# A graph network with routed feed-forwards: first norm folded into the message weights, and gates spread at full height

## The diff under test

- The first norm is not applied to x. Its mean is taken out by a centring matrix that is multiplied into the message weights (`Wc`), and its scale becomes one number for each token (`rstd`, computed on 128 x 11 values) that VectorE applies when it reads the messages from PSUM, together with the bias. The messages are all made ahead of the first sum.
- The router's bias is added by VectorE when it reads the logits, in place of one matmul for each tile.
- The three ScalarE steps of the first reciprocal are tasks of their own (`sq`, `ln`, `inv`) and stand at other places between other work. Places in the other tables move by one or two positions.
- In every remaining norm, one of three VectorE steps is done before the last ScalarE step is needed.
- `sel16`, `GT0`, `GT1`, `b2x` and the mixed selectors have 128 rows, of which those from 16 on are zero, and the gate matmuls and the b2 matmuls read all 128.
- The split of W1 is done in halves, and the small product of the attention weights moves into the first feed-forward.

```diff
-            for c in range(C):
-                ln_var(0, c)
-            pe.wait_ge(s["wts0_in"], 64)
-            def messages(c):
-                at(pe, "ln_z", c + 1)
-                for i, t in enumerate(tiles(c)):
-                    o = B_MSG[c][:, i * P:(i + 1) * P]
-                    nc.tensor.matmul(o, zT[:, t * P:(t + 1) * P], Wl0[:, :], start=True, stop=False)
-                    mm = nc.tensor.matmul(o, one[0:1, 0:1].to_broadcast([1, P]), rowW[0:1, 0:P], start=False, stop=True)
-                mm.then_inc(s["msg_ps"], 1)
...
+                nc.tensor.matmul(B_CENTER[c][:, 0:width(c)], cmat[:, :], xT[:, cols(c)], start=True, stop=True).then_inc(s["center_ps"], 1)
+            pe.wait_ge(s["wts0_in"], 32)
+            nc.tensor.matmul(B_SIDE[:, 0:P], cmat[:, :], Wl0[:, :], start=True, stop=True)
+            nc.tensor.matmul(B_SIDE[:, P:2 * P], one[0:1, 0:1].to_broadcast([1, P]), rowW[0:1, 0:P], start=True, stop=True).then_inc(s["wc0_ps"], 1)
+
+            def messages(c):
+                for i, t in enumerate(tiles(c)):
+                    mm = nc.tensor.matmul(B_MSG[c][0:rows(t), i * P:(i + 1) * P], xT[:, t * P:t * P + rows(t)], Wc[:, :], start=True, stop=True)
+                mm.then_inc(s["msg_ps"], 1)
+
             for c in range(C):
+                pe.wait_ge(s["square_set"], c + 1)
+                for t in tiles(c):
+                    mm = nc.tensor.matmul(B_ROWS[:, t:t + 1], squares[:, t * P:(t + 1) * P], meanw[:, 0:1], start=True, stop=True)
+            mm.then_inc(s["rows_ps"], 1)
+            pe.wait_ge(s["wc0_set"], 2)
             messages(0)
+            messages(1)
+            messages(2)
             sums(0)
-            messages(1)
             sums(1)
-            messages(2)
...
+                dve.wait_ge(s["msg_ps"], c + 1)
+                dve.wait_ge(s["rows_dve"], 2)
+                for i, t in enumerate(tiles(c)):
+                    r = rows(t)
+                    ins = nc.vector.scalar_tensor_tensor(out=msg[0:r, t, :], in0=B_MSG[c][0:r, i * P:(i + 1) * P], scalar=rstd[0:r, 0, t:t + 1],
+                                                         in1=Bb[0:r, :], op0=ALU.mult, op1=ALU.add)
+                ins.then_inc(s["msg_set"], 1)
...
-                    mm = nc.tensor.matmul(o, zT[:, t * P:(t + 1) * P], (Wg, rw)[l][:, :], start=True, stop=(l == 1))
-                    if l == 0:
-                        mm = nc.tensor.matmul(o, one[0:1, 0:1].to_broadcast([1, P]), rowW[0:1, P:P + E], start=False, stop=True)
+                    mm = nc.tensor.matmul(o, zT[:, t * P:(t + 1) * P], (Wg, rw)[l][:, :], start=True, stop=True)
...
-                    nc.tensor.matmul(B_GATE[q // M0 % 2][:, 0:w], sel16[:, e:e + 1].to_broadcast([16, P]), GT0[:, c % 2, 0:w],
+                    nc.tensor.matmul(B_GATE[q // M0 % 2][:, 0:w], sel16[:, e:e + 1].to_broadcast([P, P]), GT0[:, c % 2, 0:w],
...
-                        select = sel16[:, HT_EXPERTS[m][0]:HT_EXPERTS[m][0] + 1].to_broadcast([16, P])
+                        select = sel16[:, HT_EXPERTS[m][0]:HT_EXPERTS[m][0] + 1].to_broadcast([P, P])
...
+                at(dve, "ln_y0", n + 1)
+                nc.vector.scalar_tensor_tensor(out=xc, in0=xc, scalar=-0.5, in1=y, op0=ALU.mult, op1=ALU.mult).then_inc(s["ln_step"], 1)
                 at(dve, "ln_y2", n + 1)
                 nc.vector.scalar_tensor_tensor(out=v, in0=ln_bank(l, c)[:, 0:w], scalar=1.0e-5, in1=v, op0=ALU.add,
                                                op1=ALU.mult).then_inc(s["ln_step"], 1)
-                at(dve, "ln_step", 2 * n + 1)
-                nc.vector.scalar_tensor_tensor(out=v, in0=v, scalar=3.0, in1=y, op0=ALU.subtract, op1=ALU.mult).then_inc(s["ln_step"], 1)
                 at(dve, "ln_step", 2 * n + 2)
```

More of the change, by code:

```diff
@@ L103 @@
[L103 to L106, removed]
@@ L110 @@
 DVE0 = {
-    0: [("sign", 8), ("cut", 7), ("mult", 8)], 1: [("step", 8)], 2: [("sign", 9), ("mult", 9)], 3: [("step", 9), ("cut", 8)],
-    4: [("sign", 10), ("mult", 10)], 5: [("step", 10), ("cut", 9)], 6: [("sign", 11), ("mult", 11), ("step", 11)], 7: [("cut", 10)],
+    0: [("sign", 8), ("cut", 7), ("mult", 8)], 1: [("step", 8), ("sign", 9)], 2: [("v",), ("mult", 9)], 3: [("step", 9), ("cut", 8)],
+    4: [("sign", 10), ("mult", 10), ("step", 10)], 5: [("cut", 9)], 6: [("sign", 11), ("mult", 11), ("step", 11)], 7: [("cut", 10)],
@@ L130 @@
 MAIN_PE = {
[L131 to L134, removed]
@@ L135 @@
-    (4, 10): [("logits", 3)], (6, 4): [("gates", 1, 1)], (6, 6): [("turn", 3), ("mid", 1, 1)], (7, 5): [("mean", 3, 1)], (7, 8): [("var", 3, 1)],
-    (8, 4): [("logits", 4)]}
+    (0, 0): [("spread", 3)], (0, 1): [("spread", 4)], (0, 2): [("spread", 5)], (0, 3): [("turned", 1)], (0, 4): [("spread", 6), ("gates", 0, 1)],
+    (0, 5): [("spread", 7)], (0, 6): [("spread", 8)], (0, 7): [("turned", 2)], (0, 9): [("mid", 0, 1)], (1, 7): [("gates", 0, 2)],
+    (1, 10): [("mid", 0, 2)], (2, 1): [("turned", 3)], (2, 9): [("turned", 4)], (2, 10): [("turned", 5), ("gates", 1, 0)], (3, 3): [("mid", 1, 0)],
@@ L137 @@
+    (3, 10): [("turned", 6)], (4, 0): [("turned", 7)], (4, 4): [("turned", 8), ("mean", 3, 0)], (4, 7): [("var", 3, 0)], (4, 10): [("logits", 3)],
+    (6, 4): [("gates", 1, 1)], (6, 6): [("turn", 3), ("mid", 1, 1)], (7, 4): [("mean", 3, 1)], (7, 8): [("var", 3, 1)], (8, 5): [("logits", 4)]}
 MAIN_DVE = {
-    (0, 1): [("blend", 0, 0)], (0, 4): [("add", 0, 0)], (1, 1): [("mid", 0, 1)], (1, 4): [("blend", 0, 1)], (1, 6): [("add", 0, 1)],
-    (1, 7): [("top", 1)], (1, 10): [("share", 1)], (2, 1): [("rest", 1, 0)], (2, 2): [("rest", 1, 1)], (2, 3): [("mid", 0, 2)],
+    (0, 0): [("blend", 0, 0)], (0, 4): [("add", 0, 0)], (1, 0): [("mid", 0, 1)], (1, 4): [("blend", 0, 1)], (1, 6): [("add", 0, 1)],
@@ L204, in build @@
         tiny = sb("tiny", [P, 1])
-        rowW = sb("rowW", [1, P + 2 * E])
+        rowW = sb("rowW", [1, P])
+        cmat = sb("cmat", [P, P])
+        gate_bias = sb("gate_bias", [P, 2, E])
+        rstd = sb("rstd", [P, 3, T])
         gru_b = sb("gru_b", [P, 2, 2, 3])
@@ L333, in ln_bank @@
         def ln_bank(l, c):
-            return B_H[c] if l == 0 else B_SIDE
+            return B_SIDE
         def ln_buffers(l, c):
             w = width(c)
-            if (l, c) == (0, C - 1):
-                return [ln_last[:, i, 0:w] for i in range(3)]
             n = LN_AT[l, c]
@@ L443, in _ @@
                 half, pair = divmod(e, E // 2)
-                sp.dma_start(stage[:, e % 2, :], (w1_d, w3_d)[half][:, w13_part(pair)]).then_inc(s[f"w13_in{e}"], 16)
+                sp.dma_start(stage[:, e % 2, :], (w1_d, w3_d)[half][:, w13_part(pair)]).then_inc(s[f"w13_in{e % 2}"], 16)
                 if e == 1:
@@ L462, in _ @@
         def _(pool):
-            raw = [(ident[:, :], 0.0), (sel6[:, :], 0.0), (sel16f[:, :], 0.0), (tri[:, :, :], 1.0), (one[:, :], 1.0),
+            raw = [(ident[:, :], 0.0), (sel6[:, :], 0.0), (sel16f[:, :], 0.0), (tri[:, :, :], 1.0), (one[:, :], 1.0), (zero[:, :], 0.0),
                    (meanw[:, :], 1.0 / P), (eps[:, :], 1.0e-5), (above[:, :], ABOVE), (tiny[:, :], 1.0e-19)]
@@ L615, in side @@
                 kind = task[0]
-                if kind == "rec":
-                    reciprocal(task[1])
+                if kind == "sq":
+                    rec_square(task[1])
+                elif kind == "ln":
+                    rec_log(task[1])
+                elif kind == "inv":
+                    rec_first(task[1])
                 elif kind == "arg":
@@ L635, in side, with square_first, rows_log @@
                     head_products(task[1])
-            def message(c):
-                at(act, "msg_ps", c + 1)
-                k = len(tiles(c))
-                nc.scalar.copy(msg[:, c * 4:c * 4 + k, :], B_MSG[c][:, 0:k * P]).then_inc(s["msg_set"], 1)
+            def square_first(c):
+                act.wait_ge(s["center_ps"], c + 1)
+                nc.scalar.activation(squares[:, cols(c)], B_CENTER[c][:, 0:width(c)], ACT.Square).then_inc(s["square_set"], 1)
+            def rows_log():
+                act.wait_ge(s["rows_ps"], 1)
+                nc.scalar.activation(rstd[:, 0, :], B_ROWS[:, 0:T], ACT.Ln, bias=eps[:, 0:1]).then_inc(s["rows_act"], 1)
@@ L642, in _, with rows_y0, rows_y2 @@
+            def rows_y0():
+                act.wait_ge(s["rows_act"], 1)
+                nc.scalar.activation(rstd[:, 1, :], rstd[:, 0, :], ACT.Exp, scale=-0.5).then_inc(s["rows_act"], 1)
+            def rows_y2():
+                act.wait_ge(s["rows_act"], 2)
+                nc.scalar.activation(rstd[:, 2, :], rstd[:, 1, :], ACT.Square).then_inc(s["rows_act"], 1)
             act.preload_act_table_set("natural_log_exp_and_others")
             act.wait_ge(s["const_set"], CONSTS)
-            ln_square(0, 0)
@@ L645, in _ @@
-            reciprocal(0)
-            ln_square(0, 1)
-            ln_square(0, 2)
-            reciprocal(1)
-            ln_rsqrt(0, 0)
-            reciprocal(2)
-            ln_rsqrt(0, 1)
```

(138 more changed lines are left out.)

146 lines of the change are left out of this document (83 added, 63 removed).

## The computation

```python
def layernorm(x): return (x - mean(x)) / sqrt(var(x) + 1e-5)

def gnn0(z, dist, W, B):                      # layer 0
    sens = exp(-(1/dist - 1)**2 / 0.5)
    return where(dist < 1.0, sens, 0) @ (z @ W + B)

def ffn0(z):                                  # 8 experts, top 2, hidden 256
    combine = softmax of the top 2 of (z @ Wg + bg + bias)
    y = relu(z @ W1[e] + b1[e]) @ W2[e] + b2[e]
    return sum_e combine[:, e] * y

def gnn1(h, adj):                             # two GRU cells, three attention heads over adj
    ...
def ffn1(z):                                  # 8 experts, top 2, hidden 341
    y = (silu(z @ w1[e].T) * (z @ w3[e].T)) @ w2[e].T
    return sum_e gates[:, e] * y

x = x + gnn0(layernorm(x), adj)
x = x + ffn0(layernorm(x))
x = x + gnn1(layernorm(x), adj)
x = x + ffn1(layernorm(x))
```

## Baseline

| | |
|---|---|
| median of 3 runs | 608.89 us |
| the profiled execution | 606.3 us, span 604.6 us |
| TensorE matmul busy | 532.3 us (88%), 1913 instructions |
| VectorE busy | 393.5 us (65%), 713 |
| ScalarE busy | 279.2 us (46%), 450 |
| GpSimd busy | 117.0 us (19%), 176 |
| chain that ended last | PE 63%, DVE 16%, ACT 13%, issue 6% |

### Profiler output for the unedited kernel

The page is one execution under the profiler, slowest core; times in us unless marked ns, Lnnn a source line. Parts: engine busy times, 40 slices in busy tenths (PEclk is TensorE's granted clock), DMA queues, the critical chain, the costliest instruction groups (busy, mean ns, idle before and its releaser), DMA issues.

```text
span 604.6 us, 6230 instructions
## 1 busy us (share of the span) xinstructions
PE 532.3 (88%) x1913; PEld 310.7 (51%) x1913; DVE 393.5 (65%) x713; ACT 279.2 (46%) x450; POOL 117.0 (19%) x176
## 2 busy tenths in 40 slices
PE   4396598978799998999899997998879899999997
PEld 2252343534355554546444343445555577677886
DVE  3986788758367643247748958778856755555554
ACT  5996688478575522041421212111337444444443
POOL 2000000000010000000000049730103445444544
PEclk9577599979799999889999998999969999999999
DMA  9950000000000010000000014100000000000000
GB/s 295 291 142 0 2 0 0 1 0 1 1 1 0 2 47 1 0 2 1 1 0 1 26 37 119 51 27 1 1 4 0 1 1 1 17 1 1 20 0 12
DMA packets 12791, 16.74 MB, mean 28 GB/s; under 512 B 1723, under 2 KB 8126, under 8 KB 12754
## 3 DMA queue, kind: packets, MB, share of 16 engines
q1 hardware_dynamic: 12754, 16.29, 8.8%
HBM read 15.59 MB, written 0.69 MB: 27 GB/s over the span
## 4 chain that ended last, share of the span: by engine, by line
PE 63%; DVE 16%; ACT 13%; issue 6%; POOL 1%; POOLq 0%; DVEq 0%; ACTq 0%
PE bank L836 8%; PE bank L1164 8%; PE bank L838 7%; PE bank L837 7%; PE bank L994 4%; PE bank L963 4%; PE bank L865 3%; PE bank L1112 3%; DVE pr_ring L1717 2%; PE bank L1268 2%; PE bank L1153 2%; PE bank L1081 2%; PE bank L1082 2%; ACT y_units L576 2%; PE bank L845 2%
## 5 line engine op out<-in xcount | busy, mean ns | idle before, releaser
L1164 PE MATMUL bank<-pr_ring,hW 128*128 128x512 f32 (+3 forms) x198 | 94.0, 560 | 7.8 <-DVE pr_ring L1717 7.1
L1717 DVE SCALAR_TENSOR_TENSOR pr_ring<-adjT,regR,bank 128x512 f32<-128x512 f32 (+3 forms) x99 | 64.5, 679 | 26.7 <-PE bank L1153 25.4
L1828 DVE TENSOR_TENSOR adjT<-adjT,bank 128x512 f32<-128x512 f32 (+1 forms) x66 | 41.2, 624 | 58.6 <-PE bank L1268 37.6
L816 ACT ACTIVATE adjT<-bank 128x512 f32<-128x512 f32 (+1 forms) x66 | 36.2, 548 | 68.0 <-PE bank L838 68.0
L836 PE MATMUL bank<-z3hi,w13hi 128*128 128x512 f32 (+4 forms) x132 | 51.6, 391 | 5.5 <-DVE pr_ring L1832 2.6
L1164 PEld LDWEIGHTS bank<-pr_ring,hW 128*128 128x128 f32 (+1 forms) x198 | 34.4, 192 | 36.9 <-DVE pr_ring L1717 19.1
L963 PE MATMUL bank<-hr_ring,W2s 128*128 128x512 f32 (+1 forms) x96 | 50.0, 610 | 0.0
L837 PE MATMUL bank<-z3lo,w13hi 128*128 128x512 f32 (+4 forms) x132 | 49.9, 378 | 0.0
L838 PE MATMUL bank<-z3hi,w13lo 128*128 128x512 f32 (+4 forms) x132 | 49.7, 377 | 0.0
L1533 DVE TENSOR_TENSOR hr_ring<-hr_ring,bank 128x512 f32<-128x512 f32 (+1 forms) x48 | 29.6, 620 | 29.8 <-ACT hr_ring L686 18.4
L537 POOL TENSOR_TENSOR prr_ring<-adjT,adjTr 128x512 fp32r<-128x512 f32 (+4 forms) x34 | 36.1, 1060 | 54.2 <-ACT adjTr L808 51.4
(11 more groups left out here) (262 smaller groups left out, 1054.5 us busy)
## 6 DMA issues: line engine op xcount, KB each, us to landing
stage<-in_w SPq DMA_DIRECT2D x8, 341.0 KB, 3.0
adjT<-in_adjT SPq DMA_DIRECT2D x1, 2560.0 KB
adjT<-in_adjT SPq DMA_DIRECT2D x1, 1650.0 KB
adjT<-in_adjT SPq DMA_DIRECT2D x3, 512.0 KB, 6.4
adjT<-in_adjT SPq DMA_DIRECT2D x1, 1024.0 KB
W1f<-in_W SPq DMA_DIRECT2D x1, 1024.0 KB, 12.0
stage<-in_w SPq DMA_DIRECT2D x3, 256.0 KB, 3.7
xT<-in_xT SPq DMA_DIRECT2D x1, 677.0 KB, 3.7
```

Of the source, the lines that this page charges most:

```text
L816: nc.scalar.activation(s1_buf(q)[0:r, 0:w], B_H1[q % 2][0:r, 0:w], ACT.Silu).then_inc(s["s_silu"], 1)
L1164: nc.tensor.matmul(B_ACC[:, 0:w], hW[0:r, j, k * P:(k + 1) * P], ring[0:r, 0:w], start=(k == 0 and j == 0), stop=(k == K - 1 and j == T - ...
L1717: nc.vector.scalar_tensor_tensor(out=pr_ring[0:r, 4 + p % R_RING, 0:w], in0=adjT[0:r, j, cols(c)], scalar=g_col[0:r, j, k:k + 1], in1=B_F[ ...
L1828: nc.vector.tensor_tensor(sg, sg, B_GATE1[n % 2][0:r, 0:w], ALU.mult).then_inc(s["s_gated"], 1)
```

## A guess before measuring

TensorE was taken to bound most of the kernel. Savings of 13 (last feed-forward), 5 (first), 8 (start and logits) and 1 (other chunks' logits) summed to 27 us, giving 582 us, from 573 to 596.

## Timing with the edit

Run time went down by 5.7%.

The changed kernel takes 574.61 us (median of 4 runs, 572.88 to 577.46) where the kernel before takes 610.12 us on the same chip: a ratio of 0.943, 95% interval 0.9385 to 0.9475. The profiled execution took 573.15 us, with a span of 571.4 us against 604.6. Runs in the chip's slower state (the fourth of the kernel with the old start, 591.60 us, is one) are left out of the medians further on.

A forecast was written before the change was run, and what follows sets the result against it.

The forecast's parts named there:

- the main cause: Gate-spreading matmuls in both feed-forwards: their height of 16 rows costs about 0.39 us per gate, gone at full height.
- The 13 us of the last feed-forward: Last feed-forward: 39 gates at full height save about 13 us.
- The first feed-forward's discount: First feed-forward: 24 gates are worth 9 us, only 5 counted, since TensorE also waits there for weight units.
- the other chunks' logits: Router logits of the chunks after the first: 1 us saved.
- 8 us for start and logits together: Start and first router: x1 some 7 us earlier, bias records 2.4 us and a norm step 0.7 off; 8 counted.
- The loss: Second chunk: half of the start's gain can be lost where ScalarE and VectorE, only 4 to 6 us lighter, feed it.
- TensorE's backlog: Start: TensorE runs gapless from first sum to x1; first sum about 6 us earlier, x1 some 7, near 45.
- The feared way to the other side: Around gates: gaps come from semaphore waits and stay; moved tasks delay the units and cost TensorE's clock: 612 us.

The follow-up runs named there:

- the kernel with the old start: Changed kernel with the first norm, the messages and the start's order of ScalarE, VectorE and TensorE put back as before: 583.14 us, ratio 0.9603.

## Review

### Why the prediction came out right, and where it was off

The forecast was 582 us (573 to 596), and the time was 574.61. The way and the main cause held; of the 33.2 us by which the span fell, 27 had been counted, and the missing 6 are in one term, that of the start and the router. Two of the sums behind the terms do not come out as they were written.

**The main cause: the height of the gate matmuls.** Forecast: each matmul that spreads a gate over the partitions with an operand of 16 rows costs TensorE 0.39 us beyond a normal matmul, 13 us in the last feed-forward, and of 9 in the first only 5 count. The last feed-forward fell by 13.1 us and the first by 5.8. With these gate matmuls and the six b2 matmuls (which add the second layer's bias) alone put back to 16 rows in the changed kernel the time rose from 574.61 to 593.17 us: 13.6 us of it in the last feed-forward, 5.3 in the first. With them alone raised to 128 rows in the kernel before, it fell from 606.7 to 591.14. The instruction count doesn't change, nor do waits: starts 0.33, 0.42 and 0.34 us apart become 0.23. At 96 rows the cost was gone too, at 64 it was whole, so it isn't the amount of data. What costs is a change between three classes of height: matmuls of 42 rows behind a gate of 64 followed without the second change, behind a gate of 16 with it. The Trainium skill has a rule for this, in "TensorEngine Tiling (Array Packing)", Key Properties: changing the tiling mode, not merely the tile, drains TensorE; under Available Configurations its modes by rows are 128, 64 and 32. The runs agree with it: 16 and 64 rows among matmuls of 128 cost 0.39 us and 96 rows none, and 42 and 64 rows go together; that the array drains there is the page's explanation, which the traces show only as late starts.

**The 13 us of the last feed-forward** were right, but not by the sum that stood behind them: 39 gates at 0.39 us are 15.2, and no reason was given for less. TensorE's busy time in that stage did fall by 15.2 us (150.85 to 135.62), but not all of it came off the end, as the prediction assumed: TensorE stood idle 2.1 us more (6.7 to 8.8). Part of the difference is also the spread between runs: the stage takes 144.4 to 146.1 us in the five kernels with gates of full height there and 156.8 to 158.0 in the three with low ones, so the height is worth 11 to 13.6 us in it.

**The first feed-forward's discount** (5 of 9 us, for TensorE waits there for the weight units, the tiles of adjacency that ScalarE and VectorE turn into weights) was right in size in the changed kernel (5.3 us). In the kernel before, full height gave 2.6 us there, all after the last units were made. The two differ by 2.7 us. The new places of the tasks, which the prediction gave no value, may return that, but they were not tried alone, and stages repeat only within 1.7 us. The sum of 6 for this stage, with 1 for the other chunks' logits, came as 5.8.

**The term that was mis-sized: 8 us for start and logits together.** Forecast: x1 of the first chunk (its x after the graph sum) 7 us earlier, 3.1 us less from there through the router (2.4 of bias matmuls, 0.7 of a norm step), and about half of the start lost again where ScalarE and VectorE feed the second chunk. By these numbers the term is 6.6 and not 8. Measured: x1 9.3 us earlier and the router path 5.0 shorter, 14.3 at the first gate matmul. Putting back the first norm and the old order of the start made x1 7.4 us later and cost 8.5 us by the medians (10.5 by the ratios to the kernel before); putting back the router's bias matmuls and the old Newton steps made the way from x1 to the first gate 4.6 us longer and cost 2.3 (6 by the ratios). Four things were wrong in the term:
- The loss was put on the wrong part. The start's gain went through whole: with the old start, 7.4 us late at x1 was 7.6 us late at the end of the first feed-forward. ScalarE begins the second chunk's first unit as much later (48.86 us against 41.61), so folding the norm away relieves the very engines that pace that chunk. What was lost was the shortening of the router path: of 4.6 us, at most 1.4 were left at the second chunk's x1.
- The separate ScalarE steps were given no value. With the steps of each unit back to back again, and the norm still folded into the weights, the first chunk's last unit was ready 1.7 us later, x1 came 3.1 later and the kernel took 580.89 us. The old start, which has both undone, has that unit ready 7.2 us later, so the fold's share is 5.5 (the same start varies by 0.7 us there from run to run). I had read 14.7 us busy of 15 between 10 and 25 us as an engine with nothing to fill; the time was in the dependent starts, 1.10 us after a Square where an independent one came at 0.95.
- For TensorE's backlog only 1 us was counted: first sum 6 us earlier, x1 7. The first sum started 5.2 us earlier (25.43 against 30.60), and x1 9.3. In the kernel before TensorE was behind, with 4.0 us from the last ready unit to x1, against 2.1 now. Of these 1.9 us, 0.7 are the small product of the attention weights, which moved away; the rest goes along with the granted clock, 0.56 between 45 and 48 us before and 1.00 from 35 to 42 us now.
- One Newton step in place of three ahead of the gates' copy was overlooked: 2.5 us of the path from x1 to the gate (3.8 us from the gates to their copy before, 1.3 after).

The parts tried one at a time account for most of the gain. In the stages that they touch, the heights are worth 18.9 us, the start 7.6 and the path about 2, together 28.5 of 33.2, and the 1.9 us of TensorE's backlog stand beside them. The remaining 3 us are within what the stages vary by, so no value can be given to the parts not tried alone: the halved split of W1, the norm steps done ahead, and the shifted places, with the graph layer at 228.9 and 228.8 us.

**The feared way to the other side**, that the gaps belonged to the waits and stay, and that moved tasks delay the units, did not occur: with waits and places unchanged the height alone switched the gaps on and off, and no x1 came later than before.

### What to carry to other kernels

Look at start-to-start times around the odd-shaped matmul, not at its duration: a small operand among full ones cost 0.39 us each, 63 times. Padding it with zero rows to the neighbours' height (here 96 did as well as 128) took that off; of the 24.6 us, 18.9 came off the two stages that hold the gates. The matmuls of 42 rows still have their gaps in the changed kernel (0.33 and 0.34 us at the way back to 128 rows), and the same padding is open to them. Where an engine looks full but its steps form a chain, put independent steps between dependent ones as well as taking work away. When a gain may be lost at a later wait, ask which engine ends that wait: here relief of that engine carried through whole, and relief of another was mostly lost.

### What the runs showed of the hardware

- Matmuls of 16 or 64 rows between ones of 128 start 0.33 us after their predecessor and hold the next back 0.42 and the one after 0.34 or 0.35, against 0.23 (float32r, 512 columns, granted clock 1.00 or near). Matmuls of 96, 127 and 128 rows do not. The sharp line between 64 and 96 was what I had not expected. Matmuls of 42 rows start 0.34 and then 0.23 us apart behind one of 64 rows, but 0.42 and 0.34 behind one of 16.
- On ScalarE a step of 128 x 1024 that reads its predecessor's result starts 1.10 us (after a Square of 1.07 us) or 1.18 us (after an Ln of 1.15) after it, an independent one 0.95 us after a Square of 1.06. The Trainium skill, "ScalarE: Activation LUTs", What ACT_TABLE_LOAD costs, puts the overlap of ACTIVATEs back to back at about 93 ns. The changed kernel's 0.11 us agrees, but only between independent steps; dependent ones showed no overlap here.
